# Output projection in 128-row tiles: zero-padded values, and the first half's attention moved between the last value products

### What is the reference?

```python
qkv = nodes @ Wqkv.T + bqkv
q, k, v = jnp.split(qkv, 3, axis=-1)
q = q.reshape(n, H, DH) * DH ** (-0.5)      # n = 128, H = 8, DH = 96
k = k.reshape(n, H, DH)
v = v.reshape(n, H, DH)
scores = jnp.einsum('nhd,mhd->hnm', q, k)
probs = jax.nn.softmax(scores, axis=-1)
attn = jnp.einsum('hnm,mhd->nhd', probs, v).reshape(n, D)   # D = 768
attended = attn @ Wo.T + bo
return nodes + attended
```

### What was edited?

The output weight is laid out as six tiles of 128 input features in place of eight of 96. A 128-feature tile holds parts of two neighbouring heads (96+32, 64+64, 32+96), so the values of each tile are stored twice, in a buffer `vz` of 256 columns per tile: once with only the first head's columns and once with only the second's, and zeros elsewhere. Two matmuls with the two heads' probabilities then add up to the tile of transposed attention. GpSimd clears `vz` once; ScalarE copies each value half from PSUM in six pieces. The projection now uses the same slots, semaphores and passes as the other jobs, in four jobs of three units. The order of work changes on each engine, as the diff shows. `x + nodes` is written over `nodes`, and the output weight's load waits for two ring slots in place of three.

```diff
-        wo_slots = -(-NH0 * D // (GU * HF))
+        wo_slots = C * D // (GU * HF)
...
-        v = share("late", [128, 2, HF])
+        vz = share("late", [128, 2 * HC, 256])
...
-        attnT_hi = [t[0:DH0, 0:QG, :] for t in (aggT_hi, nodesT_hi)]
-        attnT_lo = [t[0:DH0, 0:QG, :] for t in (aggT_lo, nodesT_lo)]
...
+        attnT_hi = [t[:, 0:HC, :] for t in (aggT_hi, nodesT_hi)]
+        attnT_lo = [t[:, 0:HC, :] for t in (aggT_lo, nodesT_lo)]
+        xn = nodes
...
# GpSimd
+            pool.wait_ge(ef_psum, 1)
+            pool.wait_ge(count_psum, 1)
+            nc.gpsimd.memset(vz[:], 0.0).then_inc(vz_zero, 1)
...
# TensorE
-                for h in range(QG):
-                    mm = pe.matmul(banks[2 + g][0:DH0, h * 128:(h + 1) * 128], v[:, g, h * DH0:(h + 1) * DH0],
-                                   probsT[:, g, h, :], start=True, stop=True)
+                for t in range(HC):
+                    for a in range(2):
+                        mm = pe.matmul(banks[2 + g][:, t * 128:(t + 1) * 128], vz[:, g * HC + t, a * 128:(a + 1) * 128],
+                                       probsT[:, g, t + a, :], start=a == 0, stop=a == 1)
...
-            def project_out(half, g):
...
+            def project_out_hi(half, g):
+
                 pe.wait_ge(attn_hi_ready, g + 1)
...
+                products_hi(banks[6 + half], JOBS + 2 * g + half, [attnT_hi[g][:, i, :] for i in range(HC)])
...
+            def project_out_lo(half, g):
+
+                products_lo(banks[6 + half], JOBS + 2 * g + half, [attnT_lo[g][:, i, :] for i in range(HC)],
+                            (attn_lo_ready, g + 1), stop=g == 1)
...
             project(5, 0, 10)
+            attend(0)
             project(5, 1, 11)
-            attend(0)
             start_out(0)
             start_out(1)
+            project_out_hi(0, 0)
             turn_probs(1)
-            project_out(0, 0)
+            project_out_lo(0, 0)
+            project_out_hi(1, 0)
             attend(1)
-            project_out(1, 0)
-            project_out(0, 1)
-            project_out(1, 1)
+            project_out_lo(1, 0)
+            for half in range(2):
+                project_out_hi(half, 1)
+                project_out_lo(half, 1)
...
# ScalarE
+            def v_out(g):
+
+                act.wait_ge(job_used, J_N + J_L * L + QKV_JOB[4 + g] + 1)
+                act.wait_ge(vz_zero, 1)
+                for t in range(HC):
+                    cut = (t + 1) * DH0 - t * 128
+                    src = banks[g][:, t * 128:(t + 1) * 128]
+                    nc.scalar.copy(vz[:, g * HC + t, 0:cut], src[:, 0:cut])
+                    ins = nc.scalar.copy(vz[:, g * HC + t, 128 + cut:256], src[:, cut:128])
+                ins.then_inc(qkv_ready, 1)
...
-            qkv_out(4, v[:, 0, :])
+            v_out(0)
             high(j0 + 11)
             probsT_out(0)
             wo_high(0)
             exps(1)
-            qkv_out(5, v[:, 1, :])
             attn_high(0)
             wo_high(1)
+            v_out(1)
             probsT_out(1)
             wo_high(2)
+            wo_high(3)
             attn_high(1)
-            wo_high(3)
...
# VectorE
             low(j0 + 10)
+            tops(1)
             low(j0 + 11)
-            tops(1)
             wo_low(0)
             divide(1)
             attn_low(0)
             wo_low(1)
+            dve.wait_ge(nodes_ready, 2 * (L + 1))
+            V.tensor_tensor(xn[:], nodes[:], x_sb[:], ALU.add).then_inc(xn_ready, 1)
             wo_low(2)
             attn_low(1)
             wo_low(3)
-            dve.wait_ge(nodes_ready, 2 * (L + 1))
-            V.tensor_tensor(xn[:], nodes[:], x_sb[:], ALU.add).then_inc(xn_ready, 1)
```

More of the change, by code:

```diff
@@ L77, in build @@
         wo_slot = GROUPS % SLOTS
-        wo_slots = -(-NH0 * D // (GU * HF))
+        wo_slots = C * D // (GU * HF)
         assert wo_slot + wo_slots <= SLOTS
-        wo_sb = ring[0:DH0].rearrange("p s u f -> p (s u f)")[
-            :, wo_slot * GU * HF:wo_slot * GU * HF + NH0 * D].rearrange("p (h f) -> p h f", h=NH0)
+        wo_sb = ring[:].rearrange("p s u f -> p (s u f)")[
+            :, wo_slot * GU * HF:wo_slot * GU * HF + C * D].rearrange("p (c f) -> p c f", c=C)
         shared = sb("shared", [128, ET * DE + ET * 128 + ET * 64 + ET * 64])
@@ L174, in build @@
         probsT = share("late", [128, 2, QG, 128])
-        attnT_hi = [t[0:DH0, 0:QG, :] for t in (aggT_hi, nodesT_hi)]
-        attnT_lo = [t[0:DH0, 0:QG, :] for t in (aggT_lo, nodesT_lo)]
-        wo_hi, wo_lo = (t[0:DH0].rearrange("p s u f -> p (s u) f").rearrange("p (k h) f -> p k h f", h=QG)
-                        for t in (w_hi, w_lo))
-        xn = share("late", [128, D])
+        attnT_hi = [t[:, 0:HC, :] for t in (aggT_hi, nodesT_hi)]
+        attnT_lo = [t[:, 0:HC, :] for t in (aggT_lo, nodesT_lo)]
+        xn = nodes
         x1 = late([128, D])
@@ L229, in build @@
         attn_psum, attn_hi_ready, attn_lo_ready = sem("attn_psum"), sem("attn_hi_ready"), sem("attn_lo_ready")
-        wo_hi_ready, wo_lo_ready, wo_used = sem("wo_hi_ready"), sem("wo_lo_ready"), sem("wo_used")
+        vz_zero = sem("vz_zero")
         xn_ready, x1_ready = sem("xn_ready"), sem("x1_ready")
@@ L270, in wo_chunk @@
         def wo_chunk(k):
-            return wo_sb[:, k // 2 * QG:(k // 2 + 1) * QG, k % 2 * HF:(k % 2 + 1) * HF]
+            return wo_sb[:, k // 2 * HC:(k // 2 + 1) * HC, k % 2 * HF:(k % 2 + 1) * HF]
         block = ctx.enter_context(nc.Block())
@@ L576, in start_out @@
                 bias(banks[6 + half], "o", half * HF, start=True)
-            def project_out(half, g):
-                bank, k = banks[6 + half], 2 * g + half
+            def project_out_hi(half, g):
                 pe.wait_ge(attn_hi_ready, g + 1)
[L582 to L594, removed]
+                products_hi(banks[6 + half], JOBS + 2 * g + half, [attnT_hi[g][:, i, :] for i in range(HC)])
+            def project_out_lo(half, g):
+                products_lo(banks[6 + half], JOBS + 2 * g + half, [attnT_lo[g][:, i, :] for i in range(HC)],
+                            (attn_lo_ready, g + 1), stop=g == 1)
             project(0, 0, 0)
@@ L811, in attn_high @@
                 act.wait_ge(attn_psum, g + 1)
-                nc.scalar.copy(attnT_hi[g],
-                               banks[2 + g][0:DH0, :].rearrange("p (h n) -> p h n", h=QG)).then_inc(attn_hi_ready, 1)
+                nc.scalar.copy(attnT_hi[g], bank3(2 + g, HC)).then_inc(attn_hi_ready, 1)
             def wo_high(k):
                 act.wait_ge(in_wo, 16)
[L817 to L821, removed]
+                act.wait_ge(job_used, JOBS + k - JSLOTS + 1)
+                nc.scalar.copy(w_hi[:, (JOBS + k) % JSLOTS, :, :], wo_chunk(k)).then_inc(hi_ready, 1)
+            def v_out(g):
[7 more added lines that the diff above has]
+                ins.then_inc(qkv_ready, 1)
             def probsT_out(g):
@@ L1089, in attn_low @@
                 dve.wait_ge(attn_hi_ready, g + 1)
-                V.tensor_tensor(attnT_lo[g], banks[2 + g][0:DH0, :].rearrange("p (h n) -> p h n", h=QG),
+                V.tensor_tensor(attnT_lo[g], bank3(2 + g, HC),
                                 attnT_hi[g].bitcast(F32), ALU.subtract).then_inc(attn_lo_ready, 1)
             def wo_low(k):
-                dve.wait_ge(wo_hi_ready, k + 1)
-                V.tensor_tensor(wo_lo[:, k % 3, :, :], wo_chunk(k), wo_hi[:, k % 3, :, :].bitcast(F32),
-                                ALU.subtract).then_inc(wo_lo_ready, 1)
+                js = (JOBS + k) % JSLOTS
+                dve.wait_ge(hi_ready, JOBS + k + 1)
+                V.tensor_tensor(w_lo[:, js, :, :], wo_chunk(k), w_hi[:, js, :, :].bitcast(F32),
+                                ALU.subtract).then_inc(lo_ready, 1)
             low(j0 + 5)
@@ L1118, in _ @@
             wo_low(3)
-            dve.wait_ge(nodes_ready, 2 * (L + 1))
-            V.tensor_tensor(xn[:], nodes[:], x_sb[:], ALU.add).then_inc(xn_ready, 1)
             for half in range(2):
                 hs = slice(half * HF, (half + 1) * HF)
-                dve.wait_ge(wo_used, 3 + half)
+                dve.wait_ge(job_used, JOBS + 3 + half)
                 dve.wait_ge(xn_ready, 1)
@@ L1270 @@
         "we": a[pre + "We"].T.reshape(DE // 128, 128, D).transpose(1, 0, 2),
-        "wo": a[pre + "Wo"].T.reshape(NH0, DH0, D).transpose(1, 0, 2),
+        "wo": a[pre + "Wo"].T.reshape(C, 128, D).transpose(1, 0, 2),
         "biases": np.concatenate([a[pre + n].reshape(-1) for n in ("b1", "bn", "b2", "bo", "bqkv")]).reshape(BR, 128),
```

### Where does the old version spend its time?

The page is one execution under the profiler, slowest core; times in us unless marked ns, Lnnn a source line. Parts: engine busy times, 40 slices in busy tenths (PEclk is TensorE's granted clock), DMA queues, the critical chain, the costliest instruction groups (busy, mean ns, idle before and its releaser), DMA issues.

```text
span 156.9 us, 2694 instructions
## 1 busy us (share of the span) xinstructions
PE 146.3 (93%) x1005; PEld 136.9 (87%) x1005; DVE 137.2 (87%) x243; ACT 108.2 (69%) x180; POOL 2.0 (1%) x14
## 2 busy tenths in 40 slices
PE   6989999999979999979999989999999989989980
PEld 6888899998869999959999959999999979969860
DVE  6987897999889999888999978999778989886794
ACT  3069614987595898678598669498596998248930
POOL 4000000000000000000000000000000000000000
PEclk9999999999999999999999999999999999999997
DMA  4999899999999999987878990048930000000002
GB/s 132 385 423 363 296 425 418 432 425 416 428 427 421 411 423 418 371 321 247 280 259 289 343 390 7 2 94 201 238 73 0 2 4 0 0 0 4 0 31 69
DMA packets 5826, 37.13 MB, mean 237 GB/s; under 512 B 1044, under 2 KB 1622, under 8 KB 2390
## 3 DMA queue, kind: packets, MB, share of 16 engines
q1 hardware_dynamic: 5593, 36.77, 62.4%
q10 hardware_dynamic: 221, 0.20, 0.4%
HBM read 36.52 MB, written 0.39 MB: 235 GB/s over the span
## 4 chain that ended last, share of the span: by engine, by line
PE 70%; DVE 22%; ACT 4%; issue 2%; DVEq 0%; ACTq 0%
PE bank L361 16%; PE bank L358 16%; PE bank L367 15%; DVE xhat L943 4%; PE bank L483 3%; DVE w_lo L988 2%; DVE stats L933 2%; DVE shared L921 2%; PE bank L644 2%; PE bank L388 2%; PE bank L588 2%; PE bank L584 2%; PE bank L592 2%; PE bank L394 2%; DVE shared L952 2%
## 5 line engine op out<-in xcount | busy, mean ns | idle before, releaser
L988 DVE TENSOR_TENSOR w_lo<-ring,w_hi 128x1152 fp32r<-128x1152 f32 x52 | 68.8, 1352 | 2.3 <-ACT w_hi L754 2.2
L754 ACT CAST w_hi<-ring 128x1152 fp32r<-128x1152 f32 x52 | 58.7, 1158 | 8.5 <-PE bank L367 4.3
L358 PE MATMUL bank<-w_hi,aggT_hi 128*128 128x384 f32 x84 | 19.9, 344 | 0.0
L361 PE MATMUL bank<-w_lo,aggT_hi 128*128 128x384 f32 x84 | 19.4, 338 | 0.0
L367 PE MATMUL bank<-w_hi,aggT_lo 128*128 128x384 f32 x84 | 19.0, 341 | 0.0
L358 PE MATMUL bank<-w_hi,nodesT_hi 128*128 128x384 f32 x72 | 18.0, 357 | 0.0
L361 PE MATMUL bank<-w_lo,nodesT_hi 128*128 128x384 f32 x72 | 16.5, 336 | 0.0
L367 PE MATMUL bank<-w_hi,nodesT_lo 128*128 128x384 f32 x72 | 16.4, 335 | 0.0
L361 PEld LDWEIGHTS bank<-w_lo,aggT_hi 128*128 128x128 f32 x84 | 14.9, 188 | 0.4 <-DVE w_lo L988 0.4
L358 PEld LDWEIGHTS bank<-w_hi,aggT_hi 128*128 128x128 f32 x84 | 14.7, 188 | 0.6 <-ACT aggT_hi L720 0.5
L367 PEld LDWEIGHTS bank<-w_hi,aggT_lo 128*128 128x128 f32 x84 | 14.7, 188 | 0.1
(11 more groups left out here) (145 smaller groups left out, 222.0 us busy)
## 6 DMA issues: line engine op xcount, KB each, us to landing
ring<-wstream SPq DMA_DIRECT2D x26, 1152.0 KB, 9.9
ring<-wo SPq DMA_DIRECT2D x1, 2304.0 KB, 13.2
shared<-ef SPq DMA_DIRECT2D x4, 512.0 KB, 6.2
we_sb<-we SPq DMA_DIRECT2D x1, 768.0 KB, 5.1
x_sb<-x SPq DMA_DIRECT2D x1, 384.0 KB, 4.9
out<-ring SPq DMA_DIRECT2D x3, 128.0 KB, 1.7
small<-small_in ACTq DMA_DIRECT2D x1, 161.0 KB, 4.3
brow<-bias_p SPq DMA_DIRECT2D x6, 6.0 KB
```

Source lines behind the costliest of these rows:

```text
L358: pe.matmul(bank[:, 0:HF], his[i], w_hi[:, js, i, :], start=start and i == 0, stop=False)
L361: pe.matmul(bank[:, 0:HF], his[i], w_lo[:, js, i, :], start=False, stop=False)
L754: nc.scalar.copy(w_hi[:, j % JSLOTS, :, :], ring[:, g % SLOTS, part * JU:(part + 1) * JU, :]).then_inc(hi_ready, 1)
L988: V.tensor_tensor(w_lo[:, j % JSLOTS, :, :], ring[:, g % SLOTS, part * JU:(part + 1) * JU, :], w_hi[:, j % JSLOTS, :, :].bitcast(F32), ALU ...
```

### What were the times without the change?

| | before |
|---|---|
| time, median of 3 runs | 158.64 us |
| time of the profiled execution | 158.67 us |
| span of its trace | 156.9 us |
| granted TensorE clock, mean | 0.994 of full speed |
| TensorE matmul busy | 146.3 us (93%) |
| VectorE busy | 137.2 us (87%) |
| ScalarE busy | 108.2 us (69%) |
| GpSimd busy | 2.0 us (1%) |
| chain that ended last | TensorE 70%, VectorE 22%, ScalarE 4% |

### Did it help?

Run time went down by 1.0%.

| | before | after |
|---|---|---|
| time, median of 4 runs each (range) | 158.69 us (158.54 to 159.08) | 157.09 us (157.02 to 157.47) |
| ratio after to before | | 0.9898, 95% interval 0.9876 to 0.9921 |
| span of the profiled execution | 156.9 us | 155.2 us |
| granted TensorE clock, mean | 0.994 | 0.990 |
| TensorE matmul busy | 146.3 us, 1005 instructions | 145.5 us, 1001 instructions |

A forecast was written before the change was run, and what follows sets the result against it. The prediction took TensorE, running almost without a gap in the attention stage, to set the end. Its terms, -2.1 (projection), +0.8 (padding) and -0.5 (gap), gave -1.8 us, or 156.8 us, 8 in 10 within 156.1 to 158.0.

The forecast's parts named there:

- Twelve projection matmuls fewer, 2.1 us: Output projection on TensorE: 48 matmuls become 36; four take 0.69 us whatever their rows, so about 2.1 us is saved.
- Zero padding, 0.8 us given back: Attention on TensorE: each product becomes six f32 matmuls instead of four, so the two cost about 0.8 us more.
- A gap of 0.5 us ahead of the second probability transposes, filled: TensorE's 0.49 us wait there goes: second maxima skip a weight split; first attention and a hi pass run in between.
- The second attention's copy, ready about when wanted: ScalarE's copy of the second half's attention takes about as long as the one 0.5 us low pass covering it.
- The value copies in six pieces: ScalarE copies each value half in about 1 us, 0.65 us more, twice; free time and smaller weight casts offset it.
- The strongest case for a slower kernel: Six-piece copies cost 2 us each on ScalarE; 3 us of TensorE stalls against 2.1 saved give 159.2 us; slower 0.07.

### Why was the prediction right, and where its reasons were not?

The forecast was 156.8 us, 1.8 us under before; measured were 157.09 us, 1.60 us under. **The main cause is the projection's matmul count, 36 in place of 48, less what the zero padding adds.** With the 128-row layout and the padded values alone, in the old order, the projection took 2.16 us less of TensorE's time. TensorE needed 1.40 us less for the stretch from the last value products to the end of the projection (13.53 us, not 14.93 us), and the whole change needed 1.55 us less (13.38 us). A pass below is one group of such matmuls, three with the new layout and four with the old; times on TensorE are distances between starts.

- **Twelve projection matmuls fewer, 2.1 us: right.** Three 128-row matmuls take 0.52 us and four 96-row ones 0.69 us, so 0.173 us each either way. With the layout alone the projection went from 8.57 to 6.41 us. The Trainium skill, "TensorE: Matmul & The Clock Gate", section "LDWEIGHTS (loading the stationary operand)", says that a load's time goes by its columns, so that a 32x128 load takes as long as a 128x128 one; the trace agrees that rows make no difference, at 188 ns for 96 and for 128 rows.
- **Zero padding, 0.8 us given back: right.** The two attentions grew by 0.85 us. With four of the twelve products of the two attentions left out the kernel took 156.39 us, 0.70 us less than the whole change, and TensorE's stretch was 0.76 us shorter.
- **A gap of 0.5 us ahead of the second probability transposes, filled: the gap went, but the step failed in its worth and in one of its two reasons.** The forecast gave as reasons that the second maxima no longer queue behind a weight split, and that TensorE has other work in between. The first is not what did it. With the maxima alone moved ahead, the kernel took 158.59 us against 158.61 us, and the division began at 126.37 us in place of 126.44 us: with the old layout VectorE must do the same three pieces before it divides. What closes the gap is TensorE's own list, which now has two passes of the projection ahead of these transposes. The first attention comes earlier, so its copy is through (126.14 us) before they start (127.00 us). With the new order on the old layout the gap went although the division still began at 126.36 us. In the whole change the maxima's place does make the division earlier, 125.92 us against 126.64 us with the layout alone, but TensorE asks for its result only at 128.18 us, so either would do; the whole change with the maxima put back was not run. The other work, once interrupted, cost nearly as much as the gap gave. With the new order on the old layout the kernel fell by only 0.16 us (interval of the ratio 0.9977 to 0.9998). Compared with the layout alone, the new order saves TensorE 0.56 us at the gap and spends 0.47 us more inside the projection; with 0.06 us from the other parts, its net worth in TensorE's stretch is 0.15 us, where the forecast had 0.5 us.
- **The second attention's copy, ready about when wanted: not quite.** One pass stands between that attention and the products that need its copy. It begins at 131.45 us and the next products at 132.26 us, 0.81 us later, where a pass behind f32 matmuls takes 0.61 us, not the 0.5 us of the forecast. The wait is 0.2 us. ScalarE was not the late one: it stood idle for 0.22 us until the attention ended. The rest of the 0.47 us above is at the passes that follow other work or a wait: 0.61 to 0.66 us where a pass in a run takes 0.52 us.
- **The value copies in six pieces: over-sized.** They hold ScalarE for 0.62 us (120.99 to 121.61), not the 1 us of the forecast, and 0.24 us more than the single copy did, not 0.65 us. The strongest case for a slower kernel rested on 2 us each; that fell with it.
- **Left out of the forecast: where VectorE forms the sum of x and the nodes.** The diff moves it from behind the last weight split into a wait. In the kernel before, where TensorE ended at about 137.3 us, the old place cost nothing: VectorE was idle for 0.47 us before it added the second half's result. With TensorE 1.4 us faster the old place sets the end. The whole change with only this sum put back took 157.58 us, 0.49 us more; the layout alone took 157.58 us, and 157.26 us with the sum moved early. These kernels were not all timed in one session, and the intervals of their ratios touch or overlap, so the traces carry the reading: with the late sum that addition starts 0.60 and 0.72 us after TensorE's next group, with the early sum 0.26 and 0.25 us. So most of what the new order is worth beside the new layout is this one move. The 0.17 us between 157.26 and 157.09 us, the rest of the new order on all three engines, is in the trace as 0.14 us of TensorE's time, but these intervals overlap too (0.9905 to 0.9931 and 0.9876 to 0.9921).

That the sum came close is partly luck. Two parts made up for each other: the gap was credited with 0.5 us where 0.77 us of TensorE's time went (0.98 us before, 0.21 us after), and the wait and the resumed passes inside the projection, 0.47 us against the layout alone, were not counted. And TensorE's whole gain reached the end only because the diff also moved VectorE's sum, which the forecast did not look at.

### What carries over to other kernels?

Where matmuls of the same moving size cost the same with 96 and 128 contraction rows, as here at 0.173 us each, count them: fuller tiles save in proportion to the matmuls that go. Here 0.85 us of zero-padded products was worth paying for the 2.16 us that they saved. When the last engine is made faster, read again what each other engine does just before the handover: a 0.95 us addition with 0.47 us of idle time behind it turned into 0.3 to 0.5 us of the end. A filled gap is worth only what the interruption of the other work leaves of it, so compare the whole stretch and not the gap.

### What did the runs show of the hardware that was not expected?

- Small copies out of PSUM on ScalarE follow each other closely: pieces of 96, 32, 64, 64, 32 and 96 columns took 0.62 us from the first start to the next instruction, though their records last 0.19 to 0.30 us each; one copy of 384 columns takes 0.38 us.
- Three fp32r matmuls of 128x384 take 0.52 us in a run, and 0.61 us directly behind f32 matmuls (128.54 to 129.15 us in the changed kernel). Why was not tested.
